# The 74-row tile of a 1354 x 1354 product: fp16 part and remainder of its 10-row strip side by side in one lane of TensorE

### What is the reference?

```python
def _laplacian(A):
    d = jnp.sum(A, axis=-1)
    dinv = 1.0 / jnp.sqrt(d)
    return A * dinv[:, None] * dinv[None, :]

def _poly(A, theta):          # two steps: I + t0*S + t1*S@S
    t = jax.nn.sigmoid(theta)
    P = jnp.eye(N)
    seg = P
    for i in range(theta.shape[0]):
        seg = seg @ A
        P = P + seg * t[i]
    return P

S = _laplacian(adj)           # adj is 1354 x 1354, x is 1354 x 64, all fp32
S = _poly(S, theta)
S = _laplacian(S)
rank = jnp.argsort(jnp.argsort(-S, axis=-1), axis=-1)
S = S * (rank < 4)            # the four largest of each row
y = (S @ x) @ W.T + b
out = _layernorm(x + y)
```

### What does the change do?

Lanes 0 and 1 now take 904 columns of the first two strips and lane 3 the other 450 columns of both. Lane 2 takes all 1354 columns of the 10-row strip, but in the ten full blocks its weights are 32 columns wide: 16 of the fp16 part (10 rows and padding) beside 16 of the remainder, copied together by GpSimd ahead of time, so that one pass over RH makes two of the three products, and a second pass, over RL, the third. The sums of the remainder come to lie 16 rows lower; after ScalarE has taken them out, two DMAs move them up (slip), and VectorE adds them.

```diff
--- before.py
+++ after.py
@@ -51,9 +51,10 @@
     SEQ = [*range(T - 3), T - 1, T - 3, T - 2]
     QS = T - 3
     STRIP = 32
-    SIDE = N // 4
-    MAIN = N - SIDE
-    STRIPS = [(r, min(r + STRIP, LAST)) for r in range(0, LAST, STRIP)]
+    MAIN = 904
+    SIDE = N - MAIN
+    REST = 2 * STRIP
+    SLIP = 16
     HI_BY_VECTOR = [2, 5, 8]
     HALF = 5 * P
     SLOTS = 3
@@ -132,6 +133,13 @@
         late_tp = [acc[:, g, (1 + g) * BANK:(1 + g) * BANK + NLATE // 2 * P].rearrange("p (b r) -> p b r", b=NLATE // 2)
                    for g in range(2)]
         late_sum = acc[:, 0, 0:C]
+
+        slip = RT[:, 11:22, 0:2 * P].bitcast(fp32)
+
+        def both(k):
+
+            place = RT[:, 10, k * STRIP:(k + 1) * STRIP] if k < 8 else RT[:, 1, (k - 4) * STRIP:(k - 3) * STRIP]
+            return place
 
         y_dram = nc.dram_tensor("y_scratch", (N, C), fp32, kind="Internal").ap()
         col_dram = [nc.dram_tensor(f"col_scratch{n}", (T * P,), fp32, kind="Internal").ap() for n in range(3)]
@@ -190,6 +198,8 @@
         o_stored = [sem(f"o_stored{n}") for n in range(2)]
         dve_done = sem("dve_done")
         diag_added = sem("diag_added")
+        both_ready = sem("both_ready")
+        slip_landed = sem("slip_landed")
         identf_ready = sem("identf_ready")
         y_late_landed = sem("y_late_landed")
         kept_ready = sem("kept_ready")
@@ -305,6 +315,12 @@
             pool.wait_ge(y_stored, 32)
             pool.wait_ge(acc_ready, 2)
             nc.gpsimd.tensor_copy(identf[:, :], ident[:, :]).then_inc(identf_ready, 1)
+            pool.wait_ge(rt_ready, QS - 1)
+            for k in range(T - 1):
+                for h in range(2):
+                    nc.gpsimd.tensor_copy(both(k)[:, h * SLIP:(h + 1) * SLIP],
+                                          RT[:, h * BH + k, (T - 1) * P + REST:(T - 1) * P + REST + SLIP]
+                                          ).then_inc(both_ready, 1)
             for q, i in enumerate(SEQ):
                 m = rows(i) if q < T - 1 else P
                 if q >= T - 2:
@@ -396,12 +412,18 @@
                     nc.scalar.activation(prod[0:m, s, :], acc[0:m, g, 0:N], ACT.Copy,
                                          scale=t1s[0:m, :]).then_inc(prod_ready, 1)
                     return
-                nc.scalar.activation(prod[0:m, s, 0:MAIN], acc[0:m, g, 0:MAIN], ACT.Copy, scale=t1s[0:m, :])
-                for n, (r0, r1) in enumerate(STRIPS):
-                    side = slice(3 * STRIP, 3 * STRIP + r1 - r0)
-                    done = nc.scalar.activation(prod[r0:r1, s, MAIN:N], acc[side, g, n * BANK:n * BANK + SIDE],
-                                                ACT.Copy, scale=t1s[side, :])
-                done.then_inc(prod_ready, 1)
+                nc.scalar.activation(prod[0:REST, s, 0:MAIN], acc[0:REST, g, 0:MAIN], ACT.Copy, scale=t1s[0:REST, :])
+                for r in range(2):
+                    own, side = slice(r * STRIP, (r + 1) * STRIP), slice(3 * STRIP, 4 * STRIP)
+                    nc.scalar.activation(prod[own, s, MAIN:N], acc[side, g, r * BANK:r * BANK + SIDE],
+                                         ACT.Copy, scale=t1s[side, :])
+                own = slice(REST, REST + STRIP)
+                nc.scalar.activation(prod[own, s, :], acc[own, g, 0:N], ACT.Copy, scale=t1s[own, :]).then_inc(prod_ready, 1)
+                act.wait_ge(prod_ready, q + 1)
+                act.dma_start(slip[REST:LAST, 0:10, :],
+                              prod[REST + SLIP:LAST + SLIP, s, 0:10 * P].rearrange("p (b c) -> p b c", c=P)
+                              ).then_inc(slip_landed, 16)
+                act.dma_start(slip[REST:LAST, 10, 0:N - 10 * P], prod[REST + SLIP:LAST + SLIP, s, 10 * P:N]).then_inc(slip_landed, 16)
 
             def take_std(q):
                 m = rows(SEQ[q])
@@ -639,6 +661,12 @@
                 if q < T - 2:
                     dve.wait_ge(prod_ready, q + 1)
                     add_first_order(q)
+                    if q == QS:
+                        dve.wait_ge(slip_landed, 32)
+                        part = prod[REST:LAST, q % SLOTS, 0:10 * P].rearrange("p (b c) -> p b c", c=P)
+                        nc.vector.tensor_tensor(part, part, slip[REST:LAST, 0:10, :], ALU.add)
+                        part = prod[REST:LAST, q % SLOTS, 10 * P:N]
+                        then(nc.vector.tensor_tensor(part, part, slip[REST:LAST, 10, 0:N - 10 * P], ALU.add))
                 else:
                     add_second_order(q)
                 if q == 0:
@@ -819,26 +847,70 @@
                 else:
                     terms = [(P, BH + BL - 2, RH), (K2, BH + BL - 1, RL)]
 
-                def piece(n, lane, r, to, a, z_):
+                first, final = k == 0, k == ORDER[-1]
+
+                def whole(n, r, a, z_):
                     rows_k, block_k, moving = terms[n]
-                    r0, r1 = STRIPS[r]
-                    return nc.tensor.matmul(acc[lane * STRIP:lane * STRIP + r1 - r0, 0, to:to + z_ - a],
-                                            RT[0:rows_k, block_k, (T - 1) * P + r0:(T - 1) * P + r1],
-                                            moving[0:rows_k, k, a:z_],
-                                            start=k == 0 and n == 0, stop=k == ORDER[-1] and n == len(terms) - 1)
-
-                for n in range(len(terms)):
-                    for r in range(3):
-                        piece(n, r, r, 0, 0, BANK)
-                    piece(n, 3, 0, 0, MAIN, N)
-                    piece(n, 3, 1, BANK, MAIN, N)
-                    for r in range(3):
-                        piece(n, r, r, BANK, BANK, MAIN)
-                    last = piece(n, 3, 2, 2 * BANK, MAIN, N)
-                return last
+                    at_row = (T - 1) * P + r * STRIP
+                    nc.tensor.matmul(acc[r * STRIP:(r + 1) * STRIP, 0, a:z_], RT[0:rows_k, block_k, at_row:at_row + STRIP],
+                                     moving[0:rows_k, k, a:z_], start=first and n == 0, stop=final and n == len(terms) - 1)
+
+                def side(n, r):
+                    rows_k, block_k, moving = terms[n]
+                    at_row = (T - 1) * P + r * STRIP
+                    return nc.tensor.matmul(acc[3 * STRIP:4 * STRIP, 0, r * BANK:r * BANK + SIDE],
+                                            RT[0:rows_k, block_k, at_row:at_row + STRIP], moving[0:rows_k, k, MAIN:N],
+                                            start=first and n == 0, stop=final and n == len(terms) - 1)
+
+                def rest(n, a, z_):
+                    rows_k, block_k, moving = terms[n]
+                    if k < T - 1 and n == 0:
+                        return nc.tensor.matmul(acc[REST:REST + STRIP, 0, a:z_], both(k), moving[:, k, a:z_],
+                                                start=first, stop=False)
+                    return nc.tensor.matmul(acc[REST:REST + SLIP, 0, a:z_],
+                                            RT[0:rows_k, block_k, (T - 1) * P + REST:(T - 1) * P + REST + SLIP],
+                                            moving[0:rows_k, k, a:z_], start=False, stop=final and n == 1)
+
+                if k == T - 1:
+                    for n in range(2):
+                        whole(n, 0, 0, BANK)
+                        whole(n, 1, 0, BANK)
+                        rest(n, 0, BANK)
+                        side(n, 0)
+                        side(n, 1)
+                        whole(n, 0, BANK, MAIN)
+                        whole(n, 1, BANK, MAIN)
+                        rest(n, BANK, 2 * BANK)
+                        last = rest(n, 2 * BANK, N)
+                    return last
+                whole(0, 0, 0, BANK)
+                whole(0, 1, 0, BANK)
+                rest(0, 0, BANK)
+                side(0, 0)
+                side(0, 1)
+                whole(0, 0, BANK, MAIN)
+                whole(0, 1, BANK, MAIN)
+                rest(0, BANK, 2 * BANK)
+                side(1, 0)
+                whole(1, 0, 0, BANK)
+                whole(1, 1, 0, BANK)
+                rest(0, 2 * BANK, N)
+                side(1, 1)
+                rest(1, 0, BANK)
+                whole(1, 0, BANK, MAIN)
+                whole(1, 1, BANK, MAIN)
+                side(2, 0)
+                whole(2, 0, 0, BANK)
+                whole(2, 1, 0, BANK)
+                rest(1, BANK, 2 * BANK)
+                side(2, 1)
+                whole(2, 0, BANK, MAIN)
+                whole(2, 1, BANK, MAIN)
+                return rest(1, 2 * BANK, N)
 
             pe.wait_ge(prod_ready, QS - 1)
             pe.wait_ge(rt_ready, QS - 1)
+            pe.wait_ge(both_ready, 2 * (T - 1))
             for k in ORDER:
                 last = strips(k)
             last.then_inc(acc_ready, 1)
```

### What does the profiler show before the change?

The page is one execution under the profiler, slowest core; times in us unless marked ns, Lnnn a source line. Parts: engine busy times, 40 slices in busy tenths (PEclk is TensorE's granted clock), DMA queues, the critical chain, the costliest instruction groups (busy, mean ns, idle before and its releaser), DMA issues.

```text
span 224.8 us, 3679 instructions
## 1 busy us (share of the span) xinstructions
PE 214.3 (95%) x1402; PEld 120.4 (54%) x1402; DVE 161.7 (72%) x288; ACT 52.6 (23%) x71; POOL 77.9 (35%) x87
## 2 busy tenths in 40 slices
PE   6999799999999999999999999999999999999943
PEld 6955355554555555555555555555578755546633
DVE  0666798309990799819999999999249177099893
ACT  2369997704000100002020020020020261000000
POOL 4323699301000000002674664754601504506430
PEclk9999999999999999999999999999999999999995
DMA  5999399969702940060101100110100100100110
GB/s 161 355 377 417 102 190 173 170 157 214 139 3 97 225 82 0 1 186 0 21 20 20 19 19 12 25 23 12 29 3 4 28 0 13 11 0 20 21 25 6
DMA packets 34281, 19.00 MB, mean 85 GB/s; under 512 B 31471, under 2 KB 31479, under 8 KB 34267
## 3 DMA queue, kind: packets, MB, share of 16 engines
q1 hardware_dynamic: 31278, 17.06, 30.1%
q0 software_dynamic: 1536, 1.40, 3.3%
q10 hardware_dynamic: 1452, 0.36, 0.7%
HBM read 11.67 MB, written 0.71 MB: 55 GB/s over the span
## 4 chain that ended last, share of the span: by engine, by line
PE 80%; DVE 11%; ACT 4%; DMA 2%; issue 1%; DVEq 0%
PE acc L746 70%; PE acc L825 6%; PE acc L760 2%; DMA prod<-wt_dram 2%; DVE prod L598 2%; DVE RL L482 1%; ACT RH L336 1%; ACT RH L328 1%; DVE row_b L618 1%; DVE prod L668 1%; ACT RT L351 1%; PE acc L868 1%; PE tp L734 1%; DVE prod L592 1%; DVE idx L605 1%
## 5 line engine op out<-in xcount | busy, mean ns | idle before, releaser
L746 PE MATMUL acc<-RH,RT 128*128 128x512 f16 (+3 forms) x651 | 144.1, 349 | 1.8 <-DVE RL L482 1.6
L746 PEld LDWEIGHTS acc<-RH,RT 128*128 (+1 forms) x651 | 62.8, 98 | 60.5 <-issue 2.8
L319 POOL DMA_INDIRECT row_b<-y_scratch,idx x44 | 51.9, 1180 | 108.1 <-DVE idx L605 95.3
L746 PE MATMUL acc<-RL,RT 128*128 128x512 f16 (+4 forms) x341 | 85.8, 348 | 0.0
L746 PEld LDWEIGHTS acc<-RL,RT 128*128 (+3 forms) x341 | 33.2, 97 | 30.8 <-issue 0.5
L396 ACT ACTIVATE prod<-acc,t1s 128x1354 f32<-128x1354 f32 x8 | 11.1, 1388 | 57.1 <-PE acc L746 44.7
L582 DVE SCALAR_TENSOR_TENSOR prod<-A,c,prod 128x1354 f32<-128x1354 f32 (+1 forms) x9 | 14.5, 1609 | 13.1 <-ACT prod L396 6.8
L542 DVE SCALAR_TENSOR_TENSOR row_b<-A,row_a 128x1354 bf16<-128x1354 f32 (+1 forms) x11 | 16.5, 1567 | 7.9 <-DMA row_a<-col_scratch 7.9
L598 DVE TENSOR_TENSOR prod<-prod,row_a 128x1354 f32<-128x1354 f32 (+5 forms) x14 | 17.7, 1267 | 5.5 <-DMA row_a<-col_scratch 5.0
L482 DVE SCALAR_TENSOR_TENSOR RL<-A,rdS,RH 128x1354 f16<-128x1354 f32 (+1 forms) x11 | 18.3, 1661 | 4.7 <-ACT RH L336 4.2
L542 DVE SCALAR_TENSOR_TENSOR row_a<-A,row_b 128x1354 bf16<-128x1354 f32 (+1 forms) x11 | 16.5, 1563 | 7.0 <-DMA row_b<-col_scratch 7.0
(11 more groups left out here) (107 smaller groups left out, 108.5 us busy)
## 6 DMA issues: line engine op xcount, KB each, us to landing
A<-adj_dram SPq DMA_DIRECT2D x8, 677.0 KB, 11.8
row_a<-col_scratch SPq DMA_DIRECT2D x2, 677.0 KB, 4.4
A<-adj_dram SPq DMA_DIRECT2D x2, 357.0 KB, 5.0
row_b<-y_scratch,idx POOLq DMA_INDIRECT x44, 2.5
row_b<-col_scratch SPq DMA_DIRECT2D x1, 677.0 KB, 4.6
A<-adj_dram SPq DMA_DIRECT2D x2, 320.0 KB, 4.8
prod<-xt_dram SPq DMA_DIRECT2D x1, 338.5 KB, 2.1
A<-adj_dram SPq DMA_DIRECT2D x1, 338.5 KB
```

Of the source, the lines that this page charges most:

```text
L319: pool.indirect_dma_start(z[0:m, q % 2, k, :], None, y_dram[:, :], bass.IndirectOffsetOnAxis(ap=idx[0:m, q % 2, k:k + 1], axis=0)).then_in ...
L746: last = nc.tensor.matmul(acc[0:m, place, to:to + z_ - a], RT[0:rows_k, block_k, bass.ds(i * P, m)], moving[0:rows_k, k, a:z_], start=k == ...
```

### How long did it take before?

| what | us |
|---|---|
| median of 3 executions | 225.73 (225.01 to 226.48) |
| profiled execution, its own time | 226.64 |
| span of its profile | 224.8 |
| PE busy in the span | 214.3 (95%) |
| PE share of the chain that ended last | 80% |
| DVE busy, share of that chain | 161.7 (72%), 11% |
| ACT busy | 52.6 (23%) |
| POOL busy | 77.9 (35%) |
| the strips' multiplications | 288 of 1402 |

### Faster or slower?

The edit cost 0.54% of the run time.

| | before | changed |
|---|---|---|
| median of 13 executions each, us | 226.34 (225.01 to 226.84) | 227.53 (226.42 to 228.03) |
| ratio to before | 1 | 1.0054, 95% interval 1.0038 to 1.0071 |
| span of the profiled execution, us | 224.8 | 225.1 |

The change makes the kernel slower by about 1.2 us (0.4 to 0.7%). It was forecast to be 1.1 us faster.

The account below looks back on a forecast made before the run. TensorE was taken to bound the kernel: the 74-row tile's stage falls from 13.89 to 12.8 us, moving the end by 1.1 us, with added work hidden. Predicted 224.6 us, range 223.7 to 225.6.

Parts of the forecast that it names:

- the strips' stage: TensorE's stage of the 74-row tile: 29828 columns, 12.4 us, plus 0.4 filling and draining, 12.8 us; saves 1.1 us.
- The number of multiplications: TensorE in the 74-row tile: 258 multiplications for 288, at 48 ns spacing the same 12.4 us.
- The rival, lanes that hold one another up: TensorE's strips: one 512-column pass lost in each of 11 blocks, 2.3 us, net 1.2 slower, 226.9; no separate chance given.
- all behind it hangs on TensorE's end of the next tile: After the 74-row tile: TensorE's end of the next full tile sets the rest, so the kernel's end moves by 1.1 us.
- The size of what is added: 74-row tile, off the path: ScalarE 1.0 us more; VectorE awaits a 2.5 us shift, 1.9 hidden, and adds for 1.7.
- The slack it was set against: VectorE before the next tile's sums: idle 6.76 us, some 2 us later out of the 74-row tile, about 3.5 remain.
- The twenty GpSimd copies: GpSimd's small copies run long before its first gather at 105.2 us, off the path.
- The sum: Whole kernel: the stage's 1.1 us saving moves the end by 1.1 us, with the added work off the path; 224.6 us.

### Why was the prediction wrong?

The main cause: the change lengthened VectorE's part of the 74-row tile, and GpSimd has an addition for the next tile queued behind that tile's gathers, which wait for VectorE. In the kernel before this addition ended only 1.86 us ahead of the moment when it was needed; the change made it 2.7 us later, counted from the first strip, while TensorE came 1.1 us earlier. So GpSimd took over the wait and the kernel went from 226.34 to 227.53 us, ratio 1.0054 (1.0038 to 1.0071). Putting that one addition ahead of the gathers in the changed kernel gave 224.59 us, 0.9918 of before; the same move in the kernel before gave 1.0004.

Point by point:

- That the strips' stage is TensorE's, and that its length goes by the columns that the busiest lane streams: the length came out. The forecast was 12.8 us, and the stage took 12.75 us in place of 13.89. The forecast's 29828 columns add up the fullest lane block by block; the busiest single lane, lane 2, streams 29788. In 12.75 us that is 0.428 ns a column, as before (32512 columns in 13.89 us, 0.427). The number of multiplications, 258 for 288, gave the same forecast, and no run changes one without the other; at 49.4 ns each for 48.2 before it fits a little less well. The rival, lanes that hold one another up, was worth 2.3 us and did not appear. The Trainium skill says in TensorE: Matmul & The Clock Gate, Part 3, The mechanism, that tiles of the array with weights of their own compute concurrently. The trace agrees: four lanes side by side went at 0.428 ns a column each, against 0.4155 for the whole array in a full tile.
- That all behind it hangs on TensorE's end of the next tile: this was so in the kernel before, and it was taken to stay so. It is the step that failed. VectorE's start on that tile waits for two things, TensorE's sums and GpSimd's addition. The profile of the kernel before names only the one that came last, TensorE, with VectorE idle for 6.76 us. In the changed kernel the addition came last, and VectorE started 33.45 us after the first strip, where TensorE's sums alone would have let it start at 31.35.
- The size of what is added: ScalarE's part was forecast 1.0 us longer and became 0.93 (from TensorE's last strip to VectorE's first operation 3.83 us in place of 2.90). Between that operation and the first gather it was 9.97 us in place of 7.07: VectorE waited 1.28 us for the shift and added for 1.7, where 0.6 and 1.7 were forecast. The shift was there 3.2 us after ScalarE's last write, against an estimate of 2.5. Less the strips' saving, VectorE was forecast 2.2 us late. Counted from the first strip the gathers started 2.7 us later; that they stand only 2.1 us later in the span is luck, as that execution entered the strips 0.6 us sooner. The miss of 0.5 us is real but did not decide: 2.2 us are already more than the 1.86 us that GpSimd's addition had to spare.
- The slack it was set against: the forecast took VectorE's idle time, 6.76 us, less the delay and the earlier TensorE, and found 3.5 us left. In the changed kernel with the addition early 2.70 us of it were left, less than forecast but still enough for VectorE alone. But the slack that counted was GpSimd's: four gathers of 1.34 to 1.36 us, 0.3 us between them, and an addition of 0.45 us, 6.8 us that begin only when VectorE has the indices. That path left 1.86 us. In the changed kernel the addition's data were there at 183.6 us, when ScalarE had written them, and it ran at 196.6, only because four gathers stood ahead of it in GpSimd's stream; put ahead of them, it ran at 183.3. The Trainium skill (Trainium Architecture — The Big Picture, Inside one NeuronCore) says that each engine has an instruction stream of its own and that they synchronize only through semaphores, and these times agree.
- The twenty GpSimd copies: forecast to run long before the first gather, and they did, 2.8 us from 70.67 us on, with the first gather at 104.78.
- The sum: from the first strip to VectorE's start, 32.49 us before. The forecast took 1.1 off that, 31.4, and that is what came (31.35) both with the addition early and with the shift left out. In the changed kernel it was 33.45, 0.96 us more than before. The shift alone, in the kernel before, made it 33.76 and the ratio 1.0054 (1.0028 to 1.0080).

What stays open: up to VectorE's start 0.96 us are seen, and the medians lie about 1.2 us apart. The interval of the ratio comes to 0.9 to 1.6 us and holds the 0.96, so no second cause is needed, and none is shown: behind VectorE's start the profiled executions took 27.9 us in the changed kernel and 28.0 before, although its last transposes took 1.09 us in place of 0.77, at a lower granted clock.

This last stretch differs from kernel to kernel, and it blurs the sizes. With the addition early and with the shift left out, the changed kernel started VectorE at the same 31.35 us, yet the times were 224.59 and 225.45 us. The last stretch took 27.2 us in the one profiled execution and 28.2 in the other; the transposes and the products behind them took 2.1 and 3.0 us of it. So the 0.9918 is more than the strips' saving, which makes 0.995. The kernel before with the shift and the early addition came to 0.9972 (0.9948 to 0.9996) with an unchanged 32.50 us up to VectorE's start; what made it faster at all is not shown.

### What carries over to other kernels?

An engine's idle time ahead of a wait is slack only for the engine itself. Before work is put into it, list every semaphore of the wait that it ends in, and for each the instructions that stand ahead of the signal in its engine's stream: what hangs on the lengthened engine there has its own, often much smaller, slack. A short operation whose data are ready early belongs ahead of long ones that wait, above all when its result feeds the path that sets the end.

### What did the runs show of the hardware?

GpSimd's four gathers for the 74-row tile took 1.34 to 1.36 us each in the kernel before, the last two while VectorE was idle. Those of the full tiles took 0.94 to 1.00 us where they were not held up as below. The smaller tile is the dearer one by some 0.4 us a gather, 1.6 of the 6.8 us that stood ahead of the addition's end. The traces do not show why.

Beside work of VectorE on two operands from SBUF, GpSimd can be held up. Gathers of full tiles took up to 1.69 us (GpSimd's timeline of the kernel before, in the sixth tile, and VectorE's):

```profile
150.81 1.69 POOL L319 DMA_INDIRECT row_b<-y_scratch,idx  x1 [0.30 <-issue]
```

```profile
150.08 1.60 DVE L582 SCALAR_TENSOR_TENSOR prod<-A,c,prod 128x1354 f32<-128x1354 f32 x1
151.71 0.29 DVE L584 TENSOR_TENSOR prod<-prod,ident 128x128 f32<-128x128 f32 x1
152.04 1.57 DVE L598 TENSOR_TENSOR prod<-prod,row_a 128x1354 f32<-128x1354 f32 x1
```

And the addition of 128x128 took 0.43 to 0.45 us while VectorE was idle, but 1.57 us, from 183.28 us on, in the changed kernel with the addition early, where VectorE was adding the shifted rows:

```profile
183.08 1.48 DVE L671 TENSOR_TENSOR prod<-prod,RT 10x1280 f32<-10x1280 f32 x1 [1.27 <-DMA RT<-prod]
```

It was off the path there. The Trainium skill (GPSIMD Engine Reference, Specifications) says that GpSimd shares its SBUF interfaces with VectorE and that there is contention with VectorE's instructions of two SBUF inputs; the trace agrees, with 1.57 against 0.45 us for the addition and 1.69 against 0.94 for a gather.

Not every such meeting costs time. This gather of the kernel before began 0.04 us ahead of VectorE's product of two SBUF operands and took no longer than one alone:

```profile
206.15 0.94 POOL L319 DMA_INDIRECT row_b<-y_scratch,idx  x1 [0.30 <-issue]
```

```profile
206.19 0.69 DVE L598 TENSOR_TENSOR prod<-prod,row_a 128x512 f32<-128x512 f32 x1
```

The 1.69 us gather and the 1.57 us addition both began while VectorE's operation was already running.

In the tail, where TensorE idles ahead of the last transposes, its granted clock fell from 1.00 (2.4 GHz) to 0.50 (1.2 GHz), and not at the same point in each kernel. Busy time and clock of the kernel before, whose clock stood at 0.50 from 219.20 us on, then of the changed one with the addition early:

```profile
217.00:218.20 1.20, 0.00 (x0) 0.00 (x0) 1.17 (x3) 0.00 (x0) 0.00 (x0) 1.00 0.07 15
218.20:219.20 1.00, 0.77 (x4) 0.40 (x4) 0.89 (x5) 0.49 (x2) 0.00 (x0) 0.76 0.00 0
```

```profile
215.00:217.00 2.00, 0.81 (x5) 0.56 (x6) 1.86 (x7) 0.66 (x2) 0.00 (x0) 1.00 0.00 0
217.00:218.20 1.20, 1.20 (x8) 1.09 (x8) 0.63 (x3) 0.00 (x1) 0.00 (x0) 0.69 0.00 0
```

With 3.08 us of idle time the transposes took 0.77 us in the kernel before; with 3.04 us, behind 32 small multiplications put there to keep TensorE busy, 1.09 us in the changed kernel; with 2.85 us and the addition early 0.68 us, and there the products behind them took 1.41 us where they took 1.94 in the kernel before. With 4.01 us, in the kernel before with the shift added, they took 0.68 us too. So the idle time of one profiled execution does not tell the clock that the transposes got.
